# A two-layer fusion network on one core: who normalises the rows for routing, where expert numbers are loaded, and the order at the head of layer two

## The chip, the cores and the metric

One Trainium2 chip, one of its NeuronCores. The metric is the device time of one execution in microseconds (us). The work is shared by TensorE (PE), VectorE (DVE), ScalarE (ACT), GpSimd (POOL) and the queue of SyncE (SP), each of which runs its own list of instructions in order and waits on semaphores.

## The reference, cut to what matters

```
h = tokens(x, W) ++ txt                            # B=8 batches, T=164 tokens, D=256
h = h + attn0(layernorm(h), ...)                   # layer one: decayed linear attention, 16 heads
xf = layernorm(h).reshape(B*T, D)
logits = xf @ gate_w.T; top 2 of 8 experts, softmax of the two logits
h = h + shared(xf) + sum over the 2 experts of comb * (silu(xf @ wg[e].T) * (xf @ wu[e].T) @ w_down[e].T)
h = h + attn1(layernorm(h), ...)                   # layer two: softmax attention with distance decay
h = h + gelu(layernorm(h) @ w1 + b1) @ w2 + b2, times the sum of the two top gates
```

A layer norm is `(x - mean) / sqrt(var + eps)` along D. Everything is float32 at the outside; large products of the second half are made as three float16 products of a high and a low part.

## The kernel before, in words

There is no scheduler: each engine's order is written out by hand, and semaphores (`wait_ge`, `since`) tie the lists together. `h` stays in SBUF as 82 rows x (8 batches x 2 token halves x 256).

**Stage 1, attention of layer one** (about 20 to 168 us of the profile). One step for each batch b, a software pipeline: in step b the scores and mixes of batch b are computed, the norm, gate, keys, queries and values of batch b+1 are prepared, and batch b-1 gets its output projection, the residual (DVE L1445), the statistics of its second norm (`stats2`, DVE L1454 to L1458, gives `mv2`), the reciprocal deviation (`norm2`, ACT L1093 and L1095), the normed rows `x2s` (`normed2`, DVE L1467 and L1468), their transposes (`turn2`, PE L551), a copy to SBUF (`turned2`, ACT L1102 into `x2Ts`) and the routing logits (`route`, PE L561). `x2s` also goes to DRAM as `rows_in`, from which rows are gathered by expert later. In steps 1 to 4 ACT also rounds a quarter of the expert down weights to float16 (`down_high`, "the down cast", ACT L1138), and POOL then computes its low part (`down_low`, L1982). PE's order in a step ends with: values of b+1 (L492), scores (L513), `mix` (L526), `turn2(b-1)`, scores (L513), `route(b-1)`; the next step starts with `turn` (L456), scores (L513), `gate_in` (L463). The last two `turn2` are in step 7 and, for batch 7, in the transition behind it, among the products of the shared expert (L623).

**Transition** (168 to 200 us). DVE works out a plan: which tokens go to which of 28 tiles of 128 rows, and which expert each tile uses (`texpi`).

**Stage 2, the expert tiles** (200 to 309 us). For each tile j PE does `turn_x(j+1)` (L673), `up(j)` (12 products, L685), `turn_hidden(j-1)` (L694) and `down(j-2)` (9 products, L702). The expert of a tile is a number read from `texpi` into a register of PE (`expert(j)`, L677) ahead of `up` and of `down`. Tiles 11 to 26 run in a loop on PE (L734) of 4 rounds of 4 tiles; `before` is the number for `down(j-2)`, `after` the one handed on to the next tile.

**Head of layer two** (309 to about 360 us). Products of the shared expert for its groups 2 and 3 (`shared_up` L623, `shared_down` L632, whose results DVE adds to `h` in `shared_add`, L1543) lie among the start of attention 1. In `step1(b)` there are 12 units u: PE forms logits (`logits1`, L802), DVE adds the decay and takes the minimum (`least`, L1731), ACT takes exponentials (`probs`, L1272), PE transposes them (`turn_probs`, L812), and DVE and ACT copy the transposes in turn (`probs_turned`, L1744 and L1284). Between the units lie the norm of batch b+1 (`stats` DVE L1699 to L1703, `norm1` ACT L1233 and L1235, `normed` DVE L1709 and L1710, `turn1` PE L760), its keys, queries and values, and the end of batch b-1. `first_keys` (DVE L1866) builds the masked keys of batch 0. In `step1(0)` both halves of `shared_down(3, ...)` stand behind the second unit and write bank 6 and 7, which `turn_probs` needs next; so PE waits there for the semaphore `s_hsh` (h_shared), 2 for each of the four groups, until DVE has added both. POOL gathers and combines the expert rows of each batch (L2058, L2074 to L2078).

The rest (360 to 599 us) is attention 1 and the feed-forward part, in which only names of semaphore counts change.

## Time and profile before

| what | us |
|---|---|
| median of 3 runs | 613.46 |
| lowest and highest of them | 605.43, 613.68 |
| the profiled execution, own time | 601.33 |
| its span, first to last instruction | 599.5 |
| mean granted TensorE clock in it | 0.962 of full speed |

The profiled execution is one execution, quicker than all three timed ones. Its span leaves out 1.8 us around the instructions. Below, times inside the kernel are counted from the start of the span. In a timeline row the first number is the start, the second the length; the brackets at the end hold the idle time of that engine just before and what ended it. PE is the matmul side of TensorE.

### The profile page before, as it was taken

Reading aid. Unit: us, or ns where it says so; the run is one execution under the profiler, and the core shown is the slowest. Engines: PE = TensorE matmul, PEld = TensorE weight load, DVE = VectorE, ACT = ScalarE, POOL = GpSimd, SP = SyncE. Lnnn points to the kernel's source line nnn. Section 1 sums busy time; section 2 is a strip of 40 time slices with the busy share of each in tenths; the row PEclk is TensorE's granted clock in tenths of the full one; section 3 lists DMA queues with packets and bytes.
Section 4 is the critical chain, followed back from the end, with each engine's and each line's share of the span. In section 5 each row is a group of like instructions: output and inputs, shape, how many; then the busy total and the mean of one; then the engine's idle time right before and its main releaser. Section 6 shows DMA issues by size and latency. Waiting matters only on the chain.

```text
span 599.5 us, 14028 instructions
## 1 busy us (share of the span) xinstructions
PE 534.0 (89%) x4608; PEld 395.9 (66%) x4609; DVE 383.8 (64%) x1263; ACT 324.5 (54%) x979; POOL 240.9 (40%) x252
## 2 busy tenths in 40 slices
PE   6769888888988999899999878999998999888996
PEld 4547666666665677666666556777775877665774
DVE  0456676766357794444434577888886788648753
ACT  2456667555231463233322287888886788748330
POOL 4163566744001464596508873553562030003000
PEclk9789999899798999999999889999997899998999
DMA  7346100000185126222111010110110001000002
GB/s 219 98 136 212 45 25 23 23 11 13 31 326 201 56 67 217 66 63 74 43 42 52 27 34 14 33 46 25 33 48 16 11 12 24 1 24 2 1 27 64
DMA packets 25351, 37.24 MB, mean 62 GB/s; under 512 B 8654, under 2 KB 19638, under 8 KB 24446
## 3 DMA queue, kind: packets, MB, share of 16 engines
q1 hardware_dynamic: 19580, 21.36, 11.7%
q0 software_dynamic: 2880, 6.82, 4.1%
q10 hardware_dynamic: 2836, 8.37, 4.0%
q8 instruction: 29, 0.48, 0.4%
q14 instruction: 26, 0.21, 0.1%
HBM read 26.19 MB, written 6.36 MB: 54 GB/s over the span
## 4 chain that ended last, share of the span: by engine, by line
PE 61%; DVE 16%; issue 7%; ACT 7%; DMA 2%; DVEq 1%; ACTq 0%; SPq 0%
PE pair L802 6%; PE pair L965 4%; PE pair L685 4%; PE bank L812 4%; PE pair L513 4%; ACT eup L1272 4%; PE bank L702 4%; PE bank L632 3%; PE bank L538 2%; PE pair L864 2%; PE pair L842 2%; DVE eup L1731 2%; PE pair L623 2%; PE bank L932 2%; PE bank L526 2%
## 5 line engine op out<-in xcount | busy, mean ns | idle before, releaser
L1272 ACT ACTIVATE eup<-eup,mn 82x164 f32<-82x164 f32 x256 | 107.8, 423 | 42.7 <-DVE mn L1731 42.7
L1731 DVE CUSTOM_DVE_ANT_0 eup<-pair,qb 82x164 f32<-82x164 f32 x256 | 70.1, 320 | 25.9 <-PE pair L802 22.6
L802 PE MATMUL pair<-edn,eup 128*82 128x492 f16 (+1 forms) x288 | 72.3, 361 | 5.5 <-DVE edn L1866 2.1
L812 PEld LDWEIGHTS bank<-ident,eup 82*82 82x82 f32 x512 | 45.9, 124 | 29.3 <-ACT eup L1272 13.1
L812 PE MATMUL bank<-ident,eup 82*82 82x82 f32 x512 | 54.8, 241 | 9.7 <-ACT eup L1272 6.0
L1272 ACT ACTIVATION_READ_ACCUMULATOR eup<-eup,mn 82x1 f32 x256 | 48.4, 189 | 0.0
L685 PE MATMUL pair<-eup,tiles 128*128 (+1 forms) x252 | 45.5, 326 | 0.0
L513 PE MATMUL pair<-qb,eup 64*82 64x164 f32 x384 | 40.5, 323 | 5.0 <-ACT eup L1083 4.4
L802 PEld LDWEIGHTS pair<-edn,eup 128*82 128x82 f16 x288 | 30.2, 120 | 20.4 <-issue 6.9
L1438 DVE COPY_PREDICATED eup<-cmask,pair 82x656 f32<-82x656 int32 x32 | 29.1, 908 | 22.6 <-PE pair L513 22.4
L2058 POOL DMA_INDIRECT tiles<-routed_out,slot x32 | 31.4, 983 | 28.4 <-DMA routed_out<-tiles 19.8
L1957 POOL TENSOR_TENSOR eup<-eup 128x82 f32<-128x82 f32 (+3 forms) x32 | 18.1, 593 | 60.5 <-DVE eup L1411 60.5
L1994 POOL DMA_INDIRECT tiles<-rows_in,owner x14 | 14.1, 1006 | 61.3 <-DVE owner L1618 41.0
L2097 POOL TENSOR_TENSOR h<-h,rows 82x512 f32<-82x512 f32 x8 | 10.1, 1267 | 69.0 <-DVE xn L1710 69.0
L513 PEld LDWEIGHTS pair<-qb,eup 64*82 64x82 f32 x384 | 26.6, 152 | 13.3 <-issue 8.6
L1197 ACT ACTIVATE tiles<-pair 128x384 f32<-128x384 f32 x28 | 13.8, 491 | 36.5 <-PE pair L685 18.2
L685 PEld LDWEIGHTS pair<-eup,tiles 128*128 128x128 f16 x252 | 24.4, 98 | 13.2
L1192 ACT CAST tiles<-bank 128x256 f16<-128x256 f32 x28 | 10.4, 372 | 39.1 <-PE bank L673 39.1
L1967 POOL TENSOR_TENSOR eup<-eup 128x82 f32<-128x82 f32 (+3 forms) x32 | 26.6, 863 | 8.0 <-ACT eup L1068 8.0
L2074 POOL TENSOR_SCALAR tiles<-tiles,gatew 82x256 f32<-82x256 f32 x28 | 25.4, 915 | 10.9 <-DMA tiles<-routed_out,slot 10.8
L1744 DVE COPY eup<-bank 82x492 f32<-82x492 f32 (+1 forms) x48 | 28.9, 602 | 0.0
L2108 POOL CAST tiles<-x2T 128x656 f16<-128x656 f32 x4 | 2.9, 728 | 54.8 <-PE pair L932 54.8
(287 smaller groups left out, 1304.3 us busy)
## 6 DMA issues: line engine op xcount, KB each, us to landing
eup<-in_eup ACTq DMA_DIRECT2D x4, 1536.0 KB, 12.2
routed_out<-tiles SPq DMA_DIRECT2D x28, 128.0 KB, 1.7
x2T<-x2Ts SPq DMA_DIRECT2D x15, 164.0 KB, 2.3
eup<-in_w SPq DMA_DIRECT2D x2, 1024.0 KB, 8.3
eup<-in_edn SPq DMA_DIRECT2D x2, 768.0 KB, 10.3
tiles<-in_edn SPq DMA_DIRECT2D x2, 768.0 KB, 14.7
rows_in<-x2s SPq DMA_DIRECT2D x8, 160.0 KB
out<-h SPq DMA_DIRECT2D x8, 160.0 KB
```

Source lines behind the costliest of these rows:

```text
L513: last = mm(pair[PAIR[half][n]][0:TT, g, 0:GH * 2 * CH].rearrange("p (j v c) -> p j v c", v=2, c=CH)[:, :, v, :], kr[p][rows, half, COFF[r ...
L685: last = mm(bank[1 + 2 * p + half][:, 0:HALF], xgTp[p][:, kx, c, :], eupc[:, bass.ds(e * (2 * KC * UN) + (c * 2 * UN + kw * UN + half * HA ...
L702: last = mm(bank[6][:, 0:D], rhTp[p][:, kx, k, :], ednc[:, k, bass.ds(e * (2 * DN) + kw * DN, DN)], start=(k == 0 and i == 0), stop=(k == ...
L802: last = mm(bank[4 + u % 2][0:TT, 0:w * T], q1[p][:, kw, half, t * TT:(t + 1) * TT], kb[p][:, kx, half, n:n + w, :], start=(i == 0), stop= ...
L812: last = nc.tensor.transpose(bank[6 + u % 2][0:TT, (kt * w + i) * TT:(kt * w + i + 1) * TT], ring[u % 4][0:TT, i, kt * TT:(kt + 1) * TT], ...
L1272: ins = acte(ring[u % 4][0:TT, i, :], ring[u % 4][0:TT, i, :], ACT.Exp, scale=-1.0, bias=mn[:, col:col + 1], accum_out=rsum[p][:, col:col ...
L1438: v.copy_predicated(asb[half][0:TT, int(t), :, TT * t:TT * (t + 1)].rearrange("p (g j) c -> p g j c", g=2), cmask[:, :, :].rearrange("p a ...
L1731: ins = v.tensor_tensor_reduce(out=ring[u % 4][0:TT, i, :], in0=bank[4 + u % 2][0:TT, i * T:(i + 1) * T], in1=fade[t][:, half * HH + n + i ...
L1744: v.tensor_copy(pT[half][0:TT, :, n:n + w, t * TT:(t + 1) * TT], bank[6 + u % 2][0:TT, 0:NT * w * TT].rearrange("p (k h q) -> p k h q", k= ...
L1967: ins = g.tensor_tensor(kr[p][:, :, COFF[r]:COFF[r] + n], ek[:, :, COFF[r]:COFF[r] + n], ksb[:, :, 0:n], ALU.mult)
L2058: g.indirect_dma_start(yg[b % 2][:, t, k, :], None, ys_dram, bass.IndirectOffsetOnAxis(ap=slot[:, k, NT * b + t:NT * b + t + 1], axis=0)). ...
L2074: c.add(g.tensor_scalar(rows[:, t, k, :], rows[:, t, k, :], gatew[:, k, i:i + 1], None, ALU.mult))
```

## The change

Four things, on ACT, DVE and PE:

1. `norm2` on ACT also negates the means and multiplies them by the reciprocal deviations (`nmean2`, three small instructions more), and `normed2` moves from DVE to ACT: two ACTIVATE with Identity, `x * rstd + (-mean * rstd)`, with scale and bias from SBUF columns. They stand right behind `norm2`, ahead of the copies of the values and of the scores. In the transition they stand ahead of the table load.
2. In steps 1 to 4 ACT's down cast comes behind `turned2` instead of ahead of it.
3. In PE's loop over tiles one expert number is loaded at the head of a round instead of three; the other two are loaded in the first and second tile of the round, between the products of `up` and the transposes.
4. Head of layer two: `shared_down(3, 0)` is issued ahead of `step1(0)` on PE. On DVE the statistics and the norm of batch 1 come up into unit 1, around `shared_add(3, 0)` and ahead of `shared_add(3, 1)`; ACT's `norm1(1)` follows. DVE's addition of the value bias of batch 0 goes from unit 3 to unit 4.

```diff
             def norm2(b):
+                c = Chain(act, ach2, 5 * b)
                 act.wait_ge(s_mv2, b + 1)
-                acte(lnv2[:, :], mv2[:, :, 1], ACT.Ln, bias=EPSC[0:TT, 0:1]).then_inc(ach2, 1)
-                act.wait_ge(ach2, b + 1)
-                acte(rstd2[:, :], lnv2[:, :], ACT.Exp, scale=-0.5).then_inc(s_rstd2, 1)
+                c.add(acte(nmean2[:, 0, :], mv2[:, :, 0], ACT.Identity, scale=-1.0))
+                c(acte(lnv2[:, :], mv2[:, :, 1], ACT.Ln, bias=EPSC[0:TT, 0:1]))
+                c(acte(rstd2[:, :], lnv2[:, :], ACT.Exp, scale=-0.5))
+                for t in range(NT):
+                    c.add(acte(nmean2[:, 1, t:t + 1], nmean2[:, 0, t:t + 1], ACT.Identity, scale=rstd2[:, t:t + 1]))
+                c.wait()
+                c.step(5)
+
+            def normed2(b):
+                since(act, s_x2Tps, b)
+                since(act, s_x2all, 32 * b)
+                for t in range(NT):
+                    ins = acte(x2s[:, t, :], h4[:, b, t, :], ACT.Identity, scale=rstd2[:, t:t + 1], bias=nmean2[:, 1, t:t + 1])
+                ins.then_inc(s_x2, 1)
...
                 if not first:
                     norm2(b - 1)
+                    normed2(b - 1)
                 if not final:
                     values(b + 1, 1 - p)
                 plain(b, 1)
+                if not first:
+                    turned2(b - 1)
                 if down is not None:
                     down_high(down)
-                if not first:
-                    turned2(b - 1)
...
             norm2(B - 1)
+            normed2(B - 1)
             nc.scalar.preload_act_table_set("silu_and_others")
             turned2(B - 1, final=True)
...
-            def normed2(b):
-                c = Chain(dve, vch2, 4 * b + 3)
-                ht = htile(b)
-                dve.wait_ge(s_rstd2, b + 1)
-                since(dve, s_x2Tps, b)
-                since(dve, s_x2all, 32 * b)
-                c.add(v.tensor_scalar(x2s[:, 0, :], ht[:, 0, :], mv2[:, 0, 0:1], rstd2[:, 0:1], ALU.subtract, ALU.mult))
-                v.tensor_scalar(x2s[:, 1, :], ht[:, 1, :], mv2[:, 1, 0:1], rstd2[:, 1:2], ALU.subtract, ALU.mult).then_inc(s_x2, 1)
-                c.step(1)
...
             with pe.Fori(NE // 4, RT // 4 - 1) as i:
-                e = [expert(4 * i + 1), expert(4 * i + 2), expert(4 * i + 3)]
+                e = [None, None, expert(4 * i + 3)]
                 for n in range(4):
                     e.append(tile_step(4 * i + 3 + n, (3 + n) % 4, e[n + 2], e[n], more=n < 3))
...
                     logits1(b, p, u, first)
                     if first and u == 1:
-                        shared_down(GR - 1, 0)
                         shared_down(GR - 1, 1)
                         pe.wait_ge(s_hsh, 2 * GR)
...
             values1(0, 0)
             values1(0, 1)
+            shared_down(GR - 1, 0)
             step1(0, 0, first=True)
...
                         if u == 1:
                             first_keys(1)
-                            for q in range(2):
-                                shared_add(GR - 1, q)
-                        elif u == 3:
+                            stats(1, nch, s_mv1, st, mv, s_comb)
+                            shared_add(GR - 1, 0)
+                            dve.wait_ge(s_rstd1, 2)
+                            dve.wait_ge(s_xT1ps, 1)
+                            normed(1, nch, s_xn1, mv, rstd, xn)
+                            shared_add(GR - 1, 1)
+                        elif u == 4:
                             values1(0, 0)
```

The rest of the diff renumbers semaphore counts; `stats2` on DVE gets one more wait, for `x2s` of the batch before.

**Order on ACT, middle of a step of stage 1** (one with a down cast). `lnv`, `rstd`, `nmean` are small columns, `vz` the values, `eup<-pair` the scores, `xnT` the transposed rows of the next batch. Before:

```order
L1093 ACTIVATE lnv<-mv,eps_column 82x2 [waits mv2_ready]
L1095 ACTIVATE rstd<-lnv 82x2 [waits act_chain2]
L1076 COPY vz_0<-bank 82x16x16 [waits pv_ps,v_ps]
L1076 COPY vz_1<-bank 82x16x16
L1083 COPY eup<-pair 82x8x82 [waits pv_ps,scores_ps]
L1138 CAST edn<-eup 128x6x256
L1102 COPY x2Ts<-bank 128x328 [waits logits_ps,x2T_all,x2T_ps]
L1035 COPY xnT<-bank 128x328 [waits v_ps,xT_ps]
```

After:

```order
L1095 ACTIVATE nmean<-mv 82x2 [waits mv2_ready]
L1096 ACTIVATE lnv<-mv,eps_column 82x2
L1097 ACTIVATE rstd<-lnv 82x2 [waits act_chain2]
L1099 ACTIVATE nmean<-nmean,rstd 82x1 [waits act_chain2]
L1099 ACTIVATE nmean<-nmean,rstd 82x1
L1107 ACTIVATE x2s<-h,nmean,rstd 82x256 [waits x2_all,x2T_ps,act_chain2]
L1107 ACTIVATE x2s<-h,nmean,rstd 82x256
L1077 COPY vz_0<-bank 82x16x16 [waits pv_ps,v_ps]
L1077 COPY vz_1<-bank 82x16x16
L1084 COPY eup<-pair 82x8x82 [waits pv_ps,scores_ps]
L1115 COPY x2Ts<-bank 128x328 [waits logits_ps,x2T_all,x2T_ps]
L1152 CAST edn<-eup 128x6x256
```

Five instructions have come in ahead of the copies of values and scores, and the cast has gone behind the copy of the transposes.

**Order on PE, the head of a round of the tile loop.** `texpi` holds the expert numbers. Before:

```order
L734 ISA
L677 TENSOR_LOAD texpi
L677 ISA x3
L677 TENSOR_LOAD texpi
L677 ISA x3
L677 TENSOR_LOAD texpi
L677 ISA x2
L670 ISA
L673 MATMUL bank<-ident,tiles 128x128 [waits xgT_parts,xg_in0]
```

After:

```order
L735 ISA
L678 TENSOR_LOAD texpi
L678 ISA x2
L671 ISA
L674 MATMUL bank<-ident,tiles 128x128 [waits xgT_parts,xg_in0]
```

Two of three loads have left the head; in the first and in the second tile two loads now stand together between the last product of `up` and the first transpose of `turn_hidden`, where one stood.

**Order on DVE, behind unit 1 of step1(0).** `edn<-eup,heads` are the masked keys, `h<-h,bank` is `shared_add`. Before:

```order
L1866 TENSOR_TENSOR edn<-eup,heads 128x1312 [waits k1_parts,k1_buffers]
L1866 TENSOR_TENSOR edn<-eup,heads 128x1312
L1543 TENSOR_TENSOR h<-h,bank 82x512 [waits shared_down_ps] x2
L1731 ISA eup,mn<-pair,qb 82x164 [waits logits1_ps]
L1731 ISA mn 82x1
```

After:

```order
L1876 TENSOR_TENSOR edn<-eup,heads 128x1312
L1704 BN_STATS st<-h 82x6 [waits combined]
L1704 BN_STATS st<-h 82x6
L1707 BN_AGGR mv<-st 82x2 [waits dve_norm_chain]
L1708 BN_AGGR mv<-st 82x2
L1548 TENSOR_TENSOR h<-h,bank 82x512 [waits shared_down_ps]
L1714 TENSOR_SCALAR xn<-h,mv,rstd 82x256 [waits xT1_ps,rstd1]
L1715 TENSOR_SCALAR xn<-h,mv,rstd 82x256
L1548 TENSOR_TENSOR h<-h,bank 82x512 [waits shared_down_ps]
L1736 ISA eup,mn<-pair,qb 82x164 [waits logits1_ps]
L1736 ISA mn 82x1
```

The statistics and the norm of batch 1, which stood further down in units 2 and 3, are now ahead of the second `shared_add`.

## Rows read from the trace of the kernel before

**Rows 1.** The page, the chain that ended last, by engine.

```profile
PE 61%; DVE 16%; issue 7%; ACT 7%; DMA 2%; DVEq 1%; ACTq 0%; SPq 0%
```

**Rows 2.** Line L1468, second half of `normed2`: min/median/max in ns, and a waiter.

```profile
L1468 DVE TENSOR_SCALAR x2s<-h,mv,rstd x8: 402/1361/1361, 61.1 to 172.3; 82x256 f32<-82x256 f32 x4, 82x256 f32 x4
...
  PE bank L551: 9.8, 6
```

**Rows 3.** Timeline of one step of stage 1, 92 to 100 us.

```profile
93.07 0.30 ACT L1093 ACTIVATE lnv<-mv,eps_column 82x2 f32<-82x2 f32 x1 [1.28 <-DVE mv L1458]
...
93.40 0.20 ACT L1095 ACTIVATE rstd<-lnv 82x2 f32<-82x2 f32 x1
...
94.20 1.05 PE L526 MATMUL bank<-eup,vz 128*32 128x164 f32 x32
...
94.92 1.47 ACT L1138 CAST edn<-tiles 128x1536 f16<-128x1536 f32 x1
95.35 1.33 POOL L1973 TENSOR_TENSOR qb<-eup,gmask 128x656 f32<-128x656 f32 x1
95.47 1.36 DVE L1468 TENSOR_SCALAR x2s<-h,mv,rstd 82x256 f32 x1
...
96.88 0.50 PE L551 MATMUL bank<-ident,x2s 82*128 82x82 f32 x4 [1.63 <-DVE x2s L1468]
...
97.42 0.43 ACT L1102 COPY x2Ts<-bank 128x328 f32<-128x328 f32 x1 [1.02 <-PE bank L551]
...
98.03 0.75 PE L561 MATMUL bank<-gw,x2Ts 128*82 128x8 f32 x8
...
99.16 0.43 ACT L1035 COPY xnT<-bank 128x328 f32<-128x328 f32 x1 [1.30 <-PE bank L456]
```

**Rows 4.** Groups by line: ACTIVATE with a bias column (mean ns behind the busy us).

```profile
L1255 ACT ACTIVATE eup<-bank,qkb 128x164 f16<-128x164 f32 x16 | 5.4, 387 | 3.0 <-PE bank L769 3.0
```

**Rows 5.** Timeline of step 7 and the transition, 161 to 175 us.

```profile
161.95 0.30 ACT L1093 ACTIVATE lnv<-mv,eps_column 82x2 f32<-82x2 f32 x1 [4.36 <-DVE mv L1458]
...
163.49 0.47 PE L551 MATMUL bank<-ident,x2s 82*128 82x82 f32 x4 [0.77 <-issue]
...
171.94 1.28 ACT L1165 ACT_TABLE_LOAD   x1
...
173.60 0.45 PE L551 MATMUL bank<-ident,x2s 82*128 82x82 f32 x4
174.09 0.43 ACT L1102 COPY x2T<-bank 128x328 f32<-128x328 f32 x1 [0.86 <-PE bank L551]
```

**Rows 6.** Timeline of PE in the tiles, 228 to 306 us.

```profile
228.70 0.38 PE L673 MATMUL bank<-ident,tiles 128*128 128x128 f32 x2
...
272.31 0.41 PE L673 MATMUL bank<-ident,tiles 128*128 128x128 f32 x2 [0.91 <-issue]
...
305.97 1.15 PE L702 MATMUL bank<-edn,tiles 128*128 x9 [0.35 <-issue]
```

**Rows 7.** Timeline of the head of layer two, 334 to 349 us.

```profile
334.02 1.60 PE L802 MATMUL pair<-edn,eup 128*82 128x492 f16 x6 [2.14 <-DVE edn L1866]
...
335.42 6.88 PE L632 MATMUL bank<-shared_w,eup 128*82 128x256 f32 x24
...
336.58 1.58 DVE L1866 TENSOR_TENSOR edn<-eup,heads 128x1312 f16<-128x1312 f16 x2
...
343.08 0.61 PE L802 MATMUL pair<-edn,eup 128*82 128x328 f16 x3 [0.78 <-DVE h L1543]
...
344.39 0.75 DVE L1699 BATCH_NORM_STATS2 st<-h 82x6 f32<-82x256 f32 x2
...
348.31 0.50 PE L760 MATMUL bank<-ident,xn 82*128 82x82 f32 x4 [1.63 <-DVE xn L1710]
```

**Rows 8.** Windows: bounds, length, PE, PEld, DVE, ACT, POOL busy, then PEclk.

```profile
147.00:150.00 3.00, 1.14 (x34) 0.90 (x35) 2.78 (x3) 0.76 (x2) 3.00 (x3) 1.00 0.03 5
150.00:159.00 9.00, 9.00 (x76) 6.27 (x75) 1.97 (x3) 1.57 (x3) 0.91 (x1) 0.62 0.13 37
```

More of the change, by code:

```diff
@@ L158, in early_fusion_kernel @@
         rstd2 = sb("rstd2", [TT, NT])
+        nmean2 = sb("nmean2", [TT, 2, NT])
         x2s = sb("x2s", [TT, NT, D])
@@ L1305, in step1 @@
                         turned4(b - 2)
+                    if first and u == 1:
+                        norm1(1)
                     if not final:
-                        if u == 2:
+                        if u == 2 and not first:
                             norm1(b + 1)
@@ L1447, in stats2 @@
             def stats2(b):
-                c = Chain(dve, vch2, 4 * b)
+                c = Chain(dve, vch2, 3 * b)
                 ht = htile(b)
+                since(dve, s_x2, b)
                 dve.wait_ge(s_h1, b + 1)
@@ L1494, in step @@
                     queries_masked(b + 1, 1 - p)
-                if not first:
-                    normed2(b - 1)
                 if not (last or final):
@@ L1528, in _ @@
             stats2(B - 1)
-            normed2(B - 1)
             dve.wait_ge(s_al, 2)
@@ L1693, in stats @@
             def stats(b, chain, done, st_, mv_, src):
-                c = Chain(dve, chain, 4 * (B + b))
+                c = Chain(dve, chain, 4 * b + (3 if chain is vch2 else 4) * B)
                 ht = htile(b)
@@ L1706, in normed @@
             def normed(b, chain, done, mv_, rstd_, dst):
-                c = Chain(dve, chain, 4 * (B + b) + 3)
+                c = Chain(dve, chain, 4 * b + 3 + (3 if chain is vch2 else 4) * B)
                 ht = htile(b)
@@ L1793, in normed4 @@
             def normed4(b):
-                dve.wait_ge(s_rstd2, B + b + 1)
+                dve.wait_ge(s_rstd2, b + 1)
                 since(dve, s_x2Tps, B + b)
@@ L1807, in step1 @@
                             first_keys(1)
-                            for q in range(2):
-                                shared_add(GR - 1, q)
-                        elif u == 3:
+                            stats(1, nch, s_mv1, st, mv, s_comb)
[5 more added lines that the diff above has]
+                        elif u == 4:
                             values1(0, 0)
-                    if not final:
+                    if not (first or final):
                         if u == 2:
@@ L1818, in step1 @@
                             normed(b + 1, nch, s_xn1, mv, rstd, xn)
-                        elif u == 5:
+                    if not final:
+                        if u == 5:
                             turned1(b + 1)
```

2 lines of the change are left out of this document (1 added, 1 removed).

## The prediction

> **What bounds the kernel now.** I read the page's chain first, then the waits and groups by line, then the timeline of the three places that the change touches, then windows for the clock. PE makes 61% of the chain that ended last, DVE 16%, and 7% is "issue", time in which an engine waited for nothing that the profile shows [rows 1]. So PE's gaps are what can be won, and each part of the change aims at one.
>
> In stage 1, PE waited for L1468, the second half of `normed2`, in six steps, 9.8 us in all [rows 2]. One step shows why [rows 3]: `mix` (L526) is over at 95.25, but the transposes L551 start at 96.88, after a gap of 1.63 us. L1468 takes 1.36 us there, and 0.40 at its shortest, where POOL is idle [rows 2]. POOL's L1973 ends at 95.35 + 1.33 = 96.68, and L1468 ends at 96.83, 0.15 later: DVE's instruction is held until POOL's is over. The Trainium skill (GPSIMD Engine Reference, Specifications) says that GpSimd's SBUF interfaces are shared with VectorE and that instructions in a 2-port mode contend. The rows agree.
>
> In the tile loop PE has a gap of 0.91 us at the head of a round, with nothing that it waits for [rows 6]; there are four such heads. At the head of layer two it waits 2.14 us for the masked keys, then 0.78 for `shared_add`, then 1.63 for the normed rows of batch 1 [rows 7].
>
> **Part 1, `normed2` on ACT, the six steps.** From L1093's start at 93.07, ACT now does: the negated mean and the logarithm, overlapping, 0.41 (0.30 for L1093 and 0.11 more); the exponential, 0.03 + 0.20 [rows 3]; two 82x1 ones with a scale column, 0.03 + 0.20 + 0.30; then the two of 82x256. Such an ACTIVATE is not in this trace. The nearest row is 387 ns for 164 elements with one column [rows 4]; from the 0.30 of L1093 with a column and the 0.20 of L1095 without, one more column costs 0.10, and 92 more elements, at (387 - 300) / 162 = 0.54 ns each, 0.05. That is 0.54 us; I take 0.55 each, 1.1 for both. Bounds: 0.39 each, with nothing for size and column, and 0.75 each, double the row. The sum is 0.41 + 0.23 + 0.53 + 0.03 + 1.1 = 2.3 us, so `x2s` is ready at 95.37. From ACT's end to PE's start pass 0.18 us (97.42 + 0.43 = 97.85, then 98.03) [rows 3]: the transposes start at 95.55 instead of 96.88, 1.33 earlier.
>
> Not all of that is kept. The copies of values and scores, which took from 93.60 to 94.92 [rows 3], now come behind the normed rows, 95.37 to 96.70. The copy of the transposes (L1102), ready at 95.55 + 0.54 = 96.09, waits for them: 96.67 instead of 97.42. So `route` comes 0.75 us earlier, and with it all that PE queues behind it: `turn`, the scores of the next step, `gate_in`. The down cast of 1.47 us is then over at 96.67 + 0.43 + 1.47 = 98.57; L1035 would want to start at 99.16 - 0.75 = 98.41 [rows 3], so in the four steps with a cast 0.16 is lost again. Sum: 4 x 0.59 + 2 x 0.75 = 3.9 us gained. DVE loses 2.3 us of work per step; the norm of the next batch slides into the same place under POOL and becomes the one held until 96.83, but PE wants it only at 97.8, and that hides it. Bounds: nothing gained if ACT is 0.75 us slower than computed; 6 x 1.33 = 8.0 if the copies cost nothing.
>
> The Trainium skill (ScalarE: Activation LUTs, Rules for kernel authors) speaks against the move: multiplies and adds belong on VectorE. Without POOL DVE's pair takes 0.8 us by these rows against 1.1 plus the three small ones on ACT. By its figures (section "What ACT_TABLE_LOAD costs": 186 ns, 0.833 ns per element, 93 ns per pointer operand) one ACTIVATE of 256 would be an estimated 0.585 us, about what the rows give.
>
> **Part 1, where POOL is idle.** In step 7 and in the transition L1468 took 0.40 us, so the rule holds there. In step 7 L1093 starts at 161.95; `x2s` would come at 161.95 + 2.3 = 164.25 and the transposes at 164.4 instead of 163.49 [rows 5]; nothing else fills PE: 0.9 lost. In the transition ACT's pair began 0.55 us ahead of the table load at 171.94; 171.39 + 2.3 = 173.7, and PE is busy until 173.60 [rows 5], so 0.3 is lost there; but the table load of 1.28 now stands behind the normed rows and ends at 174.97, and L1102, at 174.09 before, waits for it: 0.9 lost, on the way to the plan and all tiles. Together 1.8, bounds 0.9 and 2.8. Stage 1 net: -3.9 + 1.8 = -2.1 us.
>
> **The clock.** In 147 to 150 us PE was busy 1.14 of 3.00 us, and in 150 to 159 the granted clock was 0.62 of full, a mix of the levels of 1.2 and 2.4 GHz, PE busy throughout [rows 8]. At full speed that work would take 9 x 0.62 = 5.6 us, so the episode costs up to 3.4. A gap of PE stood ahead of it that the change makes shorter, so I count 1.0 gained and keep both ends, +3.4 and -3.4, as the fall may come elsewhere.
>
> **Part 2, expert numbers.** The gap is 0.91 with three loads and a branch; one load ahead of L673 in the unrolled tiles makes none (228.70) [rows 6]. The one load that shows stands between short transposes and L702 and leaves 0.35 idle. Per round two loads go from the head; if one load takes 0.35 to 0.6, the gap shrinks by 0.7 to all of it. The two loads moved stand behind the twelve products of `up`, where one load already made no gap; the second might show with some 0.1. I take 0.75 per round, 4 rounds: -3.0 us. Bounds: 0 (the branch is the gap), and 4 x 0.91 = 3.6, all of it. What is late next is PE itself.
>
> **Part 3, head of layer two.** `shared_down(3, 0)`, half of 24 products, fills the 2.14 wait: at full clock about 2.6 us, so the first logits come some 0.45 later, at 334.45. The other half ends near 338.7. DVE then sets the end. From the first logits to its masked keys were 336.58 - 334.02 = 2.56, so these start at 337.0 and take 1.58; then the statistics, 0.75 and some 0.4 for the two aggregates, the first `shared_add`, 0.7 of the 0.78 that PE waited for one, the norm, 0.8 (ACT's pair hides behind the addition), and the second addition, 0.7 [rows 7]. That ends at 341.95, against the 343.08 at which PE went on: 1.1 earlier; with POOL holding a norm instruction 0.5. The norm of batch 1 is then done, and its 1.63 wait goes, as do the 1.15 and 0.8 of DVE from units 2 and 3: `turn1(1)`, at 348.31 before, could come up to 3.3 earlier. Against it PE now idles 3.3 us from 338.7 to 341.95, more than the 1.86 us (3.00 - 1.14) ahead of the low clock in [rows 8], and the three units of products and transposes behind it, about 4 us, would cost up to 3.4 more at the low level, of which I count 1.3. I take -2.0; bounds +1.0 and -3.5.
>
> **The sum** against the profiled execution: -2.1 - 1.0 - 3.0 - 2.0 = -8.1 us, 601.3 to 593.2. The median of the runs is 613.46, 12 us above that execution; the same saving on it gives 605.4. A measurement of this kernel can tell about 2% from no change, some 12 us: I expect a gain that is near or below that.
>
> **Rivals.**
> A, the clock decides. Fewer gaps in stage 1 and the loop let whole episodes of low clock go: two like that of [rows 8], 2 x 3.4, beside the other terms -7.1, make -14: 599.5. For it: the three terms all cut PE's idle time. Against it: the loop already runs at full clock, and part 3 makes a new gap.
> B, the gains are eaten. The load is not what costs at the loop's head (0 instead of -3.0), and the head of layer two only moves the wait to DVE's chain (0 instead of -2.0): -3.1, that is 610.4. For it: DVE's chain of 7.5 us there; against it: one load alone makes no gap.
> C, slower: ACT's chain becomes the bound of every step. Values, scores' copy and the copy for `route` all stand behind it. If it takes 3.8 us instead of 2.3, `route` comes 0.75 later than before; the point from which it decides is 3.05. Then the six steps cost 6 x 0.75 = 4.5, the last two 2 x (0.9 + 1.5) = 4.8; with parts 2 and 3, -5.0, that is +4.3: 617.8. Against it: no ACTIVATE in the trace is dear enough.
> D, the change doesn't remove the wait, since PE waits for another engine there. The waits name L1468 alone [rows 2], so this is in B.
>
> **How the numbers follow.** Chances: forecast 0.55 (600 to 609.5), A 0.22, B 0.17, C 0.06. Faster by over 2% (below 601.2) comes from most of A and a little of the forecast: 0.26. Slower by over 2% (above 625.7) needs C and more: 0.03. The rest, 0.71, is within 2%. The range from 596 to 613.5 takes in most of A and B and leaves C out.
>
> **What would show it.** Right: L551 with a gap of about 0.3 us instead of 1.63 in steps 1 to 6, and step 7's gap longer by about 0.9; L1102 of batch 7 right behind the table load; the gap at the head of a round under 0.3; a 3 us gap of PE ahead of the third unit's logits, and `turn1(1)` without a wait on DVE. Wrong: x2s instructions over 0.75 us, a gap at L694 in the first two tiles of a round as long as what the head gave back, or a span that moved mostly where the granted clock differs.

## The result, and the profile after

The changed kernel takes 584.76 us (median of 4 runs, 582.05 to 587.24), the kernel before 609.44 beside it (604.45 to 613.68). The ratio is 0.963, with a 95% interval of 0.954 to 0.973. I had forecast 605.4 us, a gain of 8; the median fell by 24.7, outside the range.

The profiled execution of the changed kernel has a time of its own of 582.05 us, a span of 580.2 and a mean granted clock of 0.975; before it was 601.33, 599.5 and 0.962. The two traces differ by 19.3 us. The start times of the same products of TensorE in both say where:

| place in the program | forecast | trace, after - before | of it, low clock at most |
|---|---|---|---|
| start, up to `turn` of batch 1 (nothing changed there) | 0 | -1.6 | +0.1 |
| steps 1 to 6 of stage 1, clock included | -3.9 - 1.0 | -9.1 | -1.8 |
| step 7 and transition | +1.8 | +1.7 | 0 |
| tiles | -3.0 | -1.2 | 0 |
| head of layer two | -2.0 | -3.4 | -3.4 |
| turn of VectorE's loop of layer two | 0 | -6.8 | -5.1 |
| end of layer two, tail | 0 | +1.1 | +1.6 |

The last column is an estimate from windows of 3 us: the sum of 3 x (1 - granted clock) over the stretch in one trace, less the same in the other. So some 8.6 of the 19.3 us lie where the two traces differ in the clock, and which stretch a trace loses to it is in part chance, as the repeats below show. At the head it can be all of the 3.4: the trace of before ran there at a low clock in two places, the changed one nowhere. Window of before (bounds, length, busy time of PE, PEld, DVE, ACT, POOL, then the granted clock):

```profile
336.00:339.00 3.00, 3.00 (x10) 1.89 (x9) 2.16 (x8) 2.47 (x12) 2.65 (x2) 0.58 0.23 63
```

The steps first. Waits of TensorE, 45 to 150 us, changed kernel (engine and line, what it waited for: us, times, longest):

```profile
PE pair L514 <- ACT eup L1084: 1.8, 5, 0.4
PE bank L562 <- ACT x2Ts L1115: 1.4, 6, 0.2
```

The 9.8 us of [rows 2] are gone; 1.4 have come in, for the copy of the transposes. The 1.8 for the scores' copy were there before. Timeline of one step (start, us, engine, line), answering to [rows 3]:

```profile
88.87 0.20 ACT L1095 ACTIVATE nmean<-mv 82x2 f32<-82x2 f32 x1 [1.27 <-DVE mv L1476]
...
89.84 2.17 POOL L1983 TENSOR_TENSOR qb<-eup,gmask 128x656 f32<-128x656 f32 x1
...
90.00 1.05 PE L527 MATMUL bank<-eup,vz 128*32 128x164 f32 x32
90.04 1.10 ACT L1107 ACTIVATE x2s<-h,nmean,rstd 82x256 f32<-82x256 f32 x2
...
90.79 1.37 DVE L1408 TENSOR_SCALAR xn<-h,mv,rstd 82x256 f32 x1
...
91.19 0.50 PE L552 MATMUL bank<-ident,x2s 82*128 82x82 f32 x4
...
91.56 0.71 ACT L1084 COPY eup<-pair 82x656 f32<-82x656 f32 x1
92.15 0.44 ACT L1115 COPY x2Ts<-bank 128x328 f32<-128x328 f32 x1
92.48 1.49 ACT L1152 CAST edn<-tiles 128x1536 f16<-128x1536 f32 x1
...
92.64 0.75 PE L562 MATMUL bank<-gw,x2Ts 128*82 128x8 f32 x8 [0.23 <-ACT x2Ts L1115]
```

ACT's chain runs from 88.87 to 91.14, 2.27 us (forecast 2.3), the two ACTIVATE of 256 elements take 0.55 each, and the transposes start 0.14 us behind the end of `mix` instead of 1.63. DVE's norm of the next batch is now the instruction held by POOL (1.37 us), and nobody waits for it. From one step's transposes to the next's pass 15.97 us instead of 17.16, where the clock is full.

Step 7 and the transition, timeline, answering to [rows 5]:

```profile
150.90 0.47 PE L552 MATMUL bank<-ident,x2s 82*128 82x82 f32 x4 [1.59 <-issue]
...
163.50 1.28 ACT L1180 ACT_TABLE_LOAD   x1
...
163.54 0.50 PE L552 MATMUL bank<-ident,x2s 82*128 82x82 f32 x4
...
164.80 0.43 ACT L1115 COPY x2T<-bank 128x328 f32<-128x328 f32 x1
...
165.28 0.75 PE L562 MATMUL bank<-gw,x2T 128*82 128x8 f32 x8 [1.24 <-ACT x2T L1115]
```

The gap grew from 0.77 to 1.59, and the copy stands right behind the table load. The tiles, timeline of TensorE, answering to [rows 6]:

```profile
231.51 0.41 PE L674 MATMUL bank<-ident,tiles 128*128 128x128 f32 x2 [0.26 <-issue]
...
234.55 0.52 PE L695 MATMUL pair<-ident,tiles 128*128 128x128 f32 x3 [0.68 <-issue]
...
238.46 0.52 PE L695 MATMUL pair<-ident,tiles 128*128 128x128 f32 x3 [0.24 <-issue]
```

The head of a round gave back its gap, and 0.24 to 0.68 us of it came again ahead of the transposes in the next two tiles. The gap of the first round was twice as long before as that of [rows 6]:

```profile
242.18 0.41 PE L673 MATMUL bank<-ident,tiles 128*128 128x128 f32 x2 [1.86 <-issue]
```

The head of layer two, timeline and windows, answering to [rows 7]:

```profile
324.15 1.41 PE L803 MATMUL pair<-edn,eup 128*82 128x492 f16 x6
325.40 2.75 PE L633 MATMUL bank<-shared_w,eup 128*82 128x256 f32 x12
...
331.39 0.61 PE L803 MATMUL pair<-edn,eup 128*82 128x328 f16 x3 [3.24 <-DVE h L1548]
...
334.22 0.45 PE L761 MATMUL bank<-ident,xn 82*128 82x82 f32 x4
```

```profile
327.00:330.00 3.00, 1.15 (x6) 0.52 (x4) 2.82 (x7) 2.23 (x11) 2.14 (x1) 1.00 0.19 51
330.00:333.00 3.00, 1.61 (x14) 1.28 (x15) 2.14 (x8) 0.20 (x1) 2.18 (x3) 1.00 0.04 16
333.00:345.00 12.00, 9.80 (x96) 7.12 (x98) 8.79 (x50) 11.51 (x50) 9.06 (x10) 1.00 0.15 40
```

The gap of 3.24 us is there as computed (3.3), batch 1's transposes (L761) wait for nothing, and the clock stayed at 1.00 behind the gap.

What I had not priced stands in the trace of before, where VectorE turns its loop over layer two's steps (the loop has two rounds, so it turns once; L1731 is the first instruction of step 5), timeline and windows of before:

```profile
452.34 0.41 DVE L1710 TENSOR_SCALAR x2s<-h,mv,rstd 82x256 f32 x1
...
455.49 0.32 DVE L1731 CUSTOM_DVE_ANT_0 eup<-pair,qb 82x164 f32<-82x164 f32 x1 [2.74 <-issue]
...
456.37 0.61 PE L802 MATMUL pair<-edn,eup 128*82 128x328 f16 x3 [2.04 <-DVE mn L1731]
```

```profile
453.00:456.00 3.00, 1.33 (x13) 0.87 (x11) 0.51 (x5) 0.26 (x1) 0.00 (x0) 1.00 0.02 5
456.00:459.00 3.00, 1.78 (x13) 1.44 (x14) 2.87 (x17) 2.65 (x12) 0.00 (x0) 0.83 0.01 3
459.00:468.00 9.00, 9.00 (x67) 6.28 (x67) 5.46 (x28) 4.94 (x23) 1.27 (x1) 0.50 0.06 19
```

VectorE stood still for 2.74 us and waited for nothing that the profile shows, TensorE waited 2.04 us for it, and then worked nine microseconds at the lower level (0.50 is 1.2 GHz). At the same place the changed kernel has no stall, and the clock is 1.00:

```profile
439.44 0.33 DVE L1736 CUSTOM_DVE_ANT_0 eup<-pair,qb 82x164 f32<-82x164 f32 x1 [0.25 <-PE pair L803]
```

```profile
443.00:452.00 9.00, 8.90 (x100) 6.68 (x99) 8.01 (x41) 8.12 (x36) 1.28 (x1) 1.00 0.06 19
```

### The profile page after: what moved, and what is told of

It reads as the page before. It is cut to its first block, busy times and chain, and to the rows that moved or that the text cites. A ratio compares the mean times of both kernels' runs of the same rounds, so it can differ in the third digit from the quotient of the medians.

```text
span 580.2 us, 14052 instructions
## 1 busy us (share of the span) xinstructions
PE 526.4 (91%) x4608; PEld 390.3 (67%) x4609; DVE 377.4 (65%) x1247; ACT 336.2 (58%) x1019; POOL 240.4 (41%) x252
## 4 chain that ended last, share of the span: by engine, by line
PE 58%; DVE 13%; ACT 8%; issue 7%; DMA 7%; SPq 4%; DVEq 0%; ACTq 0%
PE pair L803 6%; PE pair L966 5%; PE pair L686 5%; PE bank L813 4%; PE bank L703 4%; ACT eup L1287 3%; DMA tiles<-in_edn 3%; PE bank L633 3%; DMA h<-in_txt 3%; PE bank L539 2%; DVE eup L1736 2%; PE pair L865 2%; PE pair L843 2%; PE pair L514 2%; PE bank L933 2%
## 5 line engine op out<-in xcount | busy, mean ns | idle before, releaser
L1736 DVE CUSTOM_DVE_ANT_0 eup<-pair,qb 82x164 f32<-82x164 f32 x256 | 69.9, 319 | 18.6 <-PE pair L803 18.0
L803 PE MATMUL pair<-edn,eup 128*82 128x492 f16 (+1 forms) x288 | 69.4, 350 | 4.4 <-DVE h L1548 3.2
L813 PEld LDWEIGHTS bank<-ident,eup 82*82 82x82 f32 x512 | 44.2, 121 | 29.0 <-ACT eup L1287 14.2
L813 PE MATMUL bank<-ident,eup 82*82 82x82 f32 x512 | 53.2, 237 | 9.9 <-ACT eup L1287 5.7
L803 PEld LDWEIGHTS pair<-edn,eup 128*82 128x82 f16 x288 | 29.5, 117 | 18.2 <-issue 4.2
L1967 POOL TENSOR_TENSOR eup<-eup 128x82 f32<-128x82 f32 (+3 forms) x32 | 18.1, 595 | 48.6 <-DVE eup L1428 48.6
L1212 ACT ACTIVATE tiles<-pair 128x384 f32<-128x384 f32 x28 | 13.8, 491 | 36.5 <-PE pair L686 18.2
L2107 POOL TENSOR_TENSOR h<-h,rows 82x512 f32<-82x512 f32 x8 | 10.2, 1274 | 58.8 <-DVE xn L1715 58.8
L1977 POOL TENSOR_TENSOR eup<-eup 128x82 f32<-128x82 f32 (+3 forms) x32 | 24.0, 782 | 8.0 <-ACT eup L1069 8.0
```

The source lines that it names most:

```text
L803: last = mm(bank[4 + u % 2][0:TT, 0:w * T], q1[p][:, kw, half, t * TT:(t + 1) * TT], kb[p][:, kx, half, n:n + w, :], start=(i == 0), stop= ...
L813: last = nc.tensor.transpose(bank[6 + u % 2][0:TT, (kt * w + i) * TT:(kt * w + i + 1) * TT], ring[u % 4][0:TT, i, kt * TT:(kt + 1) * TT], ...
L1736: ins = v.tensor_tensor_reduce(out=ring[u % 4][0:TT, i, :], in0=bank[4 + u % 2][0:TT, i * T:(i + 1) * T], in1=fade[t][:, half * HH + n + i ...
L1977: ins = g.tensor_tensor(kr[p][:, :, COFF[r]:COFF[r] + n], ek[:, :, COFF[r]:COFF[r] + n], ksb[:, :, 0:n], ALU.mult)
```

## The experiments

Times are medians; a ratio is against the kernel before on the same chip. "Cost of the clock" is the sum of 3 x (1 - granted clock) over the windows of 3 us of a stretch. It is what the stretch could have been shorter by at most.

**One part at a time.** `norm_only` has parts 1 and 2 of the change (norm on ScalarE, cast later), `loads_only` the loads and `head_only` the head of layer two; the edits are those of the diff.

`norm_only`. 

> The kernel before with the first part alone: ScalarE normalises layer one's rows for routing and the down cast comes later; loads and head of layer two as before. Theory S (each part is worth what the two traces show at its place): the steps of layer one come every 16.0 to 16.2 us instead of 17.15, the 1.6 us gap of TensorE ahead of batch t-1's transposes is gone in steps 1 to 6 and the turn of the last batch costs 2 to 3 us of it; 5 to 8 us faster than before in all. Theory C (the clock decided, the parts are small): steps of 16.5 us and 3 to 4 us faster as I forecast, and the rest of the 24 us only in executions where the granted clock stays up. On the 2.7 us stall of VectorE at the end of its loop of layer two and the clock of 0.50 behind it: if the layout of VectorE's program makes it (19 instructions fewer here, as in the changed kernel), it is absent and the kernel is 12 to 15 us faster; if it is chance or comes of the time of arrival, it may be there.

588.79 us, ratio 0.969 (0.963 to 0.975), 16.7 us faster. The waits are those of the changed kernel (1.4 us for the copy), the steps come every 15.97 us, and there is no stall of VectorE. That is theory S with the stall gone, by a little more than the 12 to 15 us expected.

`loads_only`. 

> The kernel before with only the expert numbers loaded between products. Theory S: as in the two traces, 0.4 us a round less, 1.2 us in all, since the loads that stood together at the loop's head (1.86 us of gap) now each show 0.24 to 0.68 us ahead of a down product. My forecast was 3.0 us. VectorE's program is as before: if its layout makes the 2.7 us stall at the end of the loop of layer two, the stall is in this profile again, and the low clock behind it.

604.86 us, ratio 0.999 (0.995 to 1.003). Against before, TensorE gained 1.04 us between the last tile ahead of the loop and the end of the loop. The stall is there. Timeline of VectorE:

```profile
452.83 0.33 DVE L1731 CUSTOM_DVE_ANT_0 eup<-pair,qb 82x164 f32<-82x164 f32 x1 [2.77 <-issue]
```

`head_only`. 

> The kernel before with only the head of layer two in the new order. Theory S: from the first transposes of layer two to the second batch's, 3.5 to 4.5 us less, since the waits for the normalised rows and the values go and the 3 us gap ahead of the third unit's logits doesn't lower the clock. My forecast was 2.0 us with the clock lowered behind that gap. VectorE's program has as many instructions as before at the loop of layer two: if the layout makes the 2.7 us stall, it is there.

606.67 us, ratio 1.003 (0.998 to 1.008). From batch 0's transposes to batch 2's it is 2.2 us shorter than before, where I expected 3.5 to 4.5, and the time didn't fall; its profiled execution (612.96 us, the slowest of its twelve) lost up to 15.4 us to the clock in the steps of stage 1, whose program is that of before. The stall is there:

```profile
464.01 0.33 DVE L1733 CUSTOM_DVE_ANT_0 eup<-pair,qb 82x164 f32<-82x164 f32 x1 [2.62 <-issue]
```

**The stall: layout or chance?** VectorE's program has 19 instructions fewer ahead of this loop after the change. Three kernels move the loop and nothing else, with semaphore increments (`settle`) where VectorE waits for its input: 19 on the changed kernel, 9 on it, and 40 on the kernel before.

```diff
+            for _ in range(19):
+                settle()
             dve.wait_ge(s_txt, 32)
```

`after_pad19`. 

> The changed kernel with 19 semaphore increments on VectorE at its start, where it waits for its input, so that the loop of layer two stands at the same places of its program as in the kernel before. If the layout makes the 2.7 us stall at the loop's end and the low clock behind it, both are back and the kernel is 5 to 8 us slower than the changed one (590 to 592 us); if not, 582 to 587 us.

590.88 us, ratio 0.972 (0.966 to 0.978), 14.6 us below before; the changed kernel was 24.7 and, run again, 23.6 below. Its six runs (587.87 to 593.98) all lie above the ten of the changed kernel (581.36 to 587.62), but the repeat was on another chip, and its ratio, 0.971, hardly differs; the firm evidence is in the traces. The stall is back, and the stretch around it takes 30.6 us instead of 22.1:

```profile
444.10 0.33 DVE L1738 CUSTOM_DVE_ANT_0 eup<-pair,qb 82x164 f32<-82x164 f32 x1 [2.74 <-issue]
```

`before_pad40`. 

> The kernel before with 40 semaphore increments on VectorE where it waits for its input: nothing else. Four kernels with the loop of layer two at instructions 803 to 1098 of VectorE's program (counted in the built program) show the 2.6 to 2.8 us stall at the loop's turn, two with it at 784 to 1079 don't. Theory P (pages): the stall comes when those 296 instructions touch three pages of 256 instructions, which with these two facts puts a page's start at 824 to 842; here the loop starts at 843, so no stall, the low clock behind it is gone too, and the kernel is 5 to 8 us faster than before (ratio 0.987 to 0.992). Theory N (any number of pads, or fewer instructions on VectorE, decides): the stall stays and the time is that of before.

599.17 us, ratio 0.989 (0.981 to 0.997): 9.2 us faster than before in the medians, some 7 by the ratio, by 40 increments that compute nothing. No stall; from 451 to 460 us the clock is 1.00, and the same stretch is 6.8 us shorter than before:

```profile
448.67 0.33 DVE L1733 CUSTOM_DVE_ANT_0 eup<-pair,qb 82x164 f32<-82x164 f32 x1 [0.73 <-PE pair L802]
```

```profile
451.00:460.00 9.00, 8.30 (x99) 6.42 (x92) 7.99 (x42) 7.95 (x35) 2.80 (x3) 1.00 0.10 26
```

`after_pad9`. 

> The changed kernel with 9 semaphore increments on VectorE at its start: the loop of layer two at 793 to 1088. It lies between the place without the stall (784) and the one with it (803). Theory P: stall or none, by where the page's start lies (stall if it is at 824 to 832, none if at 833 to 842); with the stall 5 to 8 us slower than the changed kernel, without it the same. A stall of another length, or a smaller one, would speak against pages.

593.95 us, ratio 0.979 (0.969 to 0.988), 14.4 us below before, 9 to 11 above the changed kernel's medians, more than the 5 to 8 expected. The stall is there, and longer; I had written that another length would speak against the theory of pages. Windows behind it:

```profile
444.42 0.32 DVE L1738 CUSTOM_DVE_ANT_0 eup<-pair,qb 82x164 f32<-82x164 f32 x1 [3.88 <-issue]
```

```profile
444.00:447.00 3.00, 1.27 (x5) 0.64 (x6) 2.53 (x16) 1.72 (x8) 0.00 (x0) 0.51 0.01 3
447.00:462.00 15.00, 15.00 (x100) 11.63 (x99) 8.64 (x42) 8.67 (x36) 1.27 (x1) 0.50 0.04 12
```

So the stall goes with the loop's place, not with the change: 19 increments bring it, 40 take it away. All eighteen traces of this study agree: where the loop, 296 instructions long, starts at instruction 793 or 803 of VectorE's program, it stalls at its turn (six kernels, 2.6 to 3.9 us); where it starts at 784 or 843, it doesn't (twelve). The Trainium skill (Runtime: NRT & Kernel Launch, Instruction fetch mechanics) says that instructions are fetched in blocks of 256 and that a taken branch to a target outside the current window of two pages has to wait for a fetch. An estimate by that rule: a page would start at 824 to 832, and the stalling loops are those that touch three pages. The traces fit it at all four places. But the start of the page was itself fitted to three of them, so only 843, forecast before it ran, was a test; the 3.88 us at 793 against 2.62 to 2.77 at 803 are not explained by it, and the fetch itself shows in no trace. What is shown is the effect of the place; the cause behind it is argued.

**Which half of part 1 gains?**

`cast_late_only` makes this edit in ScalarE's `step` of the kernel before; `norm_cast_early` is `norm_only` with these lines in the old order.

```diff
-                if down is not None:
-                    down_high(down)
                 if not first:
                     turned2(b - 1)
+                if down is not None:
+                    down_high(down)
```

`cast_late_only`. 

> The kernel before with the down cast of ScalarE behind its copy of x2T, the rows still normalised by VectorE. Theory R (the rows' normalising, held by GpSimd, is what the steps wait for): the gap of 1.3 to 1.9 us ahead of the transposes stays in steps 1 to 6 and the step's period stays at 17.1 us; 0 to 0.3 us a step. Theory D (the cast's place is part of the gain): 0.3 to 0.5 us a step less, since the router's logits don't wait for a copy behind a 1.3 us cast. The stall on VectorE is there (loop at 803 to 1098).

602.85 us, ratio 0.988 (0.977 to 1.000). `norm_cast_early`. 

> The changed first part with the down cast ahead of the copy of x2T, as in the kernel before. Theory R: the gap ahead of the transposes is gone, the step takes 16.1 to 16.5 us. Theory D: the copy of x2T comes 1.4 us later in steps 1 to 6 (the six with a cast), TensorE waits for it ahead of the router's logits by 0.6 to 1.4 us, and the step is back at 16.7 to 17.1 us. No stall on VectorE (loop at 784 to 1079).

598.99 us, ratio 0.984 (0.973 to 0.995), without the stall. Waits of TensorE, 45 to 150 us, the first kernel and then the second:

```profile
PE bank L551 <- DVE x2s L1468: 7.9, 5, 1.6
```

```profile
PE bank L562 <- ACT x2Ts L1115: 6.6, 5, 1.6
```

Neither alone shortens a step. Where the clock was full in both traces, the cast moved alone gives 17.16 us, and the norm moved alone 17.35: the wait for the rows becomes one for the copy, which stands behind the cast. In the kernel before, the cast ran while everybody waited for VectorE and cost nothing; with the rows early it is what is late next. Both theories were half right: the cast's place gives nothing by itself, and once the norm is moved it is worth 1.4 us (17.35 to 15.97). `norm_cast_early` is still 9.4 us below before in the median with steps no shorter; what it has in common with `before_pad40` is that the stall is gone.

**The rest of the gains.** Four kernels on one chip.

`after_again`. 

> The changed kernel unaltered, for a second trace beside the next three on one chip. 582 to 588 us; no stall on VectorE; steps of layer one 16.0 us; the place and number of the stretches at the low clock may differ from the first trace (there at 150 to 159 and 504 us).

582.74 us, ratio 0.971 (0.965 to 0.977). The gaps are at the same places, the stretches of low clock only in part: that of 150 to 159 us in the first trace is absent, and one follows the gap at the head of layer two, behind which the first trace kept its full clock (timeline and window):

```profile
331.69 1.04 PE L803 MATMUL pair<-edn,eup 128*82 128x328 f16 x3 [3.47 <-DVE h L1548]
```

```profile
333.00:336.00 3.00, 3.00 (x15) 2.12 (x14) 2.00 (x11) 1.10 (x5) 2.84 (x3) 0.50 0.00 0
```

```diff
                 up(j, p, e)
                 if before is None:
                     before = expert(j - 2)
-                after = expert(j + 1) if more else None
                 turn_hidden(j - 1, 1 - p)
                 down(j - 2, p, before)
+                after = expert(j + 1) if more else None
```

`after_spread`. 

> The changed kernel with the load of the next tile's expert number behind the down products, so that no two of the loads stand together except at one place a round. In the traces one load alone costs TensorE nothing, two together 0.24 to 0.38 us (0.68 the first time), three together 0.91. Theory A (a load is hidden when it stands alone): the gaps ahead of the transposes of the hidden rows go and the loop takes another 1.5 to 2.3 us less than in the changed kernel. Theory B (each load costs about 0.3 us wherever it stands): the gaps only move, within 0.5 us.

582.51 us, ratio 0.969 (0.963 to 0.976). In the loop it gained 2.46 us against before where the changed kernel gained 1.07: 1.4 more, a little below what theory A said. The gaps at L695 are gone, and what is left stands ahead of L674, timeline of TensorE:

```profile
237.68 0.41 PE L674 MATMUL bank<-ident,tiles 128*128 128x128 f32 x2 [0.46 <-issue]
...
241.55 0.41 PE L674 MATMUL bank<-ident,tok 128*128 128x128 f32 x2 [0.20 <-issue]
...
270.46 0.41 PE L674 MATMUL bank<-ident,tok 128*128 128x128 f32 x2 [0.16 <-issue]
```

`head_down_late`: `shared_down(GR - 1, 0)` back ahead of `shared_down(GR - 1, 1)`. 

> The changed kernel with the first half of the last shared down product back behind the second unit's logits; the rest of the new head stays. Theory V (VectorE's order, with the rows normalised in the second unit and the values later, is what gained 3.3 us): the 3.24 us gap ahead of the third unit's logits shrinks by the 2.7 us of the product that now stands in it, but VectorE's chain starts earlier too; second batch's transposes within 0.8 us of the changed kernel. Theory F (the filler's place is part of the gain): VectorE's add of that product waits for TensorE and the rows come later; 1.5 to 3 us of the 3.3 us are lost.

581.48 us, ratio 0.967 (0.961 to 0.973). Timeline of TensorE:

```profile
322.44 2.65 PE L803 MATMUL pair<-edn,eup 128*82 128x492 f16 x6 [2.16 <-DVE edn L1876]
...
324.89 5.74 PE L633 MATMUL bank<-shared_w,eup 128*82 128x256 f32 x24
...
331.40 0.61 PE L803 MATMUL pair<-edn,eup 128*82 128x328 f16 x3 [0.77 <-DVE h L1548]
...
334.24 0.45 PE L761 MATMUL bank<-ident,xn 82*128 82x82 f32 x4
```

It started this stretch 1.4 us earlier than the changed kernel and lost that to a low clock (0.71 in 321 to 324 us) in it, so the equal starts of L803 and L761 are partly luck. What holds is that the gap fell from 3.24 to 0.77 and the time isn't worse: the filler's place is worth nothing that shows, VectorE's order is what gains, as theory V had it.

`after_spread` makes that edit in `tile_step`. `best1` has the loads as there, batches 6 and 7 normalised by VectorE with the old `normed2` (ScalarE does only the logarithm and the exponential for them), and 53 increments, so that the loop starts at 843.

```diff
+                if final:
+                    normed2(b - 1)
                 masked(b, 1, DIAG1)
...
             stats2(B - 1)
+            normed2(B - 1)
```

> The changed kernel with three things more: the loads spread as in the run before; batches 6 and 7 normalised for routing by VectorE again (it is idle there and GpSimd isn't at work), which should take 0.6 to 0.9 us off the 1.59 us gap in step 7 and 0.9 off the last batch's chain; and 53 semaphore increments on VectorE at its start, so that its loop of layer two starts at instruction 843, where the kernel before with 40 of them had no stall. 3 to 4 us faster than the changed kernel where the clock is the same; if the increments themselves cost or the chain isn't the bound, the same as it.

582.32 us, ratio 0.969 (0.965 to 0.974). The trace shows each gain at its place: the loop -2.58 us, step 7's gap halved, and the stretch behind it 1.1 us shorter.

```profile
152.06 0.47 PE L552 MATMUL bank<-ident,x2s 82*128 82x82 f32 x4 [0.79 <-issue]
```

Its profiled execution took 578.08 us, the lowest of any here, but its eight runs reach up to 583.67, and by the median it can't be told from the changed kernel: the 3 to 4 us expected did not come in time. Span times mean granted clock, a rough measure of the work at full clock, is 561 to 564 us in its runs and 566 to 567 in the repeat of the changed kernel; what it gained there it lost to the clock. The increments cost nothing that shows.

**Do the parts add up?** Alone they made 16.7 less, 0.6 less and 1.2 more, together 16.1, against 23.6 to 24.7 for the whole. So the parts again, beside the first one.

`norm_again`. 

> The kernel with the first part alone, again, as the base for the next two on one chip: 586 to 591 us.

588.93 us, ratio 0.970 (0.965 to 0.974).

`norm_head`. 

> The first part and the new head of layer two, loads as before. Theory G (the head's gain is real and was covered by scatter of the clock in the kernel with the head alone): 2.5 to 3.5 us less than the first part alone. Theory Z (the head gives nothing in time, as alone): within 1 us of it.

585.65 us, ratio 0.966 (0.961 to 0.970): 3.3 below the base.

`norm_loads`. 

> The first part and the loads between products, head as before. Theory G: 1.1 us less than the first part alone, which its times can hardly tell, and -1.1 in the trace between the loop's first and last round. Theory Z: nothing.

586.54 us, ratio 0.966 (0.961 to 0.970): 2.4 below the base.

`head_pad40`: the new head and the 40 increments on the kernel before. 

> The kernel before with the new head and with 40 semaphore increments on VectorE, so that its loop of layer two starts at instruction 843 and the stall is gone. Theory G: the stall's 7 to 9 us and the head's 2.8 together, 595 to 597 us (ratio 0.982 to 0.986). Theory Z: the stall's alone, 598 to 600 us (0.987 to 0.991).

599.82 us, ratio 0.976 (0.967 to 0.986), runs from 588.90 to 606.51: its ratio is below both ranges and nearer to theory G's, its median is in Z's. Its trace has the head at 41.56 us against 44.54 in `before_pad40`, 3.0 less, as G has it. On top of the first part the others add up: -18.2 - 3.3 - 2.4 = -23.9. That this meets the 23.6 to 24.7 so closely is partly luck: the 2.4 us of the loads are twice the 1.1 that the traces show in the loop. What loads and head gave beside the old steps is drowned in the scatter of the clock there, which a last table shows. Cost of the clock in the steps (45 to 150 us) and behind the loop's turn (435 to 480 us), in us:

| kernels (profiled executions) | steps | loop's turn |
|---|---|---|
| before | 1.7 | 5.1 |
| loads_only | 1.7 | 3.4 |
| head_only | 15.4 | 5.1 |
| cast_late_only | 5.1 | 3.4 |
| norm_cast_early | 6.8 | 0 |
| before_pad40, head_pad40 | 5.1, 1.7 | 0 |
| after_pad19, after_pad9 | 0, 0 | 6.8, 10.2 |
| after, after_again, norm_only, norm_head, norm_loads, after_spread, head_down_late | 0 | 0 |
| norm_again, best1 | 1.7, 1.7 | 0 |

The seven kernels whose steps still have a wait of 1.3 us or more lost 5.4 us to the clock in them on average (3.7 without `head_only`), the eleven without it 0.3. That is one trace of each kernel. And only the kernels with the stall lost any at the loop's turn.

## Why the prediction was wrong, by its steps

**What bounds the kernel.** TensorE's gaps were rightly read as what can be won, but I looked at gaps only where the change touches the text. The 2.74 us stall of VectorE in the trace of before carried no line of the diff and had no term and no rival. This is the step that failed: the term for VectorE's program outside the edited places stood at nothing, and the runs showed 6.8 us in the traces and 7 to 9 in time (`before_pad40`), 5.1 of the 6.8 being time at the low clock behind the stall. That the change takes instructions out of VectorE's program ahead of a loop was plain from the order of its instructions. Which way that would cut was not: 10 fewer would have left it, as the place 793 shows.

**Part 1, six steps: right mechanism, the term mis-sized.** Forecast 0.75 us a step (0.59 with a cast), measured 1.19 at full clock, 17.16 - 15.97, so about 7 instead of 3.9. ACT's chain was right to 0.03 us. Two sizes were not. The hand-overs from ACT to PE that I took at 0.18 us were 0.05 in both cases (91.14 to 91.19, 92.59 to 92.64). The 0.18 of [rows 3] were no hand-over: L561 there has no wait, PE was still at the scores L513. The copies, put at 1.33 us, took 1.11 up to L1115's start (91.04 to 92.15), the first 0.10 of it under the second ACTIVATE. And the cast behind L1115 cost the next step nothing of the 0.16.

**Part 1, step 7 and transition: right.** +1.8 forecast, +1.7 between the first two traces. Both lose up to 5.1 us to the clock in this stretch, at different places in it; between `loads_only` and `norm_only`, which have none from step 6's to step 7's transposes, step 7 alone costs 1.1. `best1` took 0.8 of it back, and 1.1 in the transition.

**The clock: right direction, too small.** I counted 1.0 and kept 3.4 for one episode. The steps held several: up to 5.4 us on average before, 0.3 after. Rival A (-14, 0.22) was nearest to what came, and its reason held for the steps. So did one of my own signs of being wrong, in part: some 8.6 of the 19.3 us lie where the granted clock differs. In the loop over tiles the clock was full all along, as A's own counter-argument said.

**Part 2, loads: too large, 1.1 instead of 3.0.** A load alone behind `up` was free, as seen before. Two together were not: I allowed 0.1 for the second, and the gap that it made was 0.24 to 0.38, and 0.68 in the first round. The starts of the tiles close the sum. The way into the head of a round became 1.6, 1.2, 1.1 and 1.1 us shorter, 4.9 in all; I had taken 0.91 us for all four gaps, from the one that I showed, while the first was 1.86. The first two tiles of a round, 3.5 us apart before, became 0.3 to 0.9 longer each, 3.8 in all. A half of rival B came true here.

**Part 3, head: right mechanism, the size met partly by luck.** VectorE set the end as computed, a gap of 3.24 us stood where 3.3 was forecast, and `turn1(1)` had no wait. The 3.4 us between the first two traces compare a head with up to 3.4 us of low clock and one with none. Four traces have the new head and full clock throughout (`after`, `after_pad9`, `norm_head`, `head_pad40`), one the old head and full clock (`norm_again`). From batch 0's transposes to batch 1's they take 18.5 to 18.6 us against 21.9: the 3.3 of the forecast. To batch 2's they take 41.5 to 41.9 against 43.7: 2.1 are left, a loss that I had not priced. The 1.3 us for the clock were not paid: over all traces, ten with the new head against eight with the old, the clock cost up to 1.2 us there against 2.3, and the head is 2.7 us shorter on average. Six of the ten do have a low clock there. So the -2.0 was about right by two errors that cancel.

**The median.** I put the saving of one execution on the median of the runs. Since a part of the saving is time at the low clock that most executions of before have and the profiled one (601.33, below the lowest of the four timed runs, 604.45) had less of, the median fell by more than the trace, 24.7 against 19.3. The other runs bear that out: beside `after_again`, span times (1 - mean granted clock) has a median of 29 us in the twelve runs of before and of 14 in the six of the changed kernel, and span times the clock 574 and 567. By this rough estimate some 15 of the 24 us are time at the low clock, among them what follows VectorE's stall, and some 7 are work and waits at full clock.

## What to carry to other kernels

Before pricing a change, list every gap of every engine that ends in "issue", the turns of its loops above all, wherever it is: removing or adding a few instructions ahead of a loop can switch a stall on or off that costs more than the edit, and some increments ahead of the loop, where its engine waits anyway, test it cheaply. A wait that goes leaves whatever hid in its shadow as the next wait, so look for what stands between: here the norm and the cast had to move together. Where runs of one kernel scatter by 2%, compare the starts of the same products in two traces, with the granted clock beside them, before adding up medians.

## What the runs showed of the hardware

VectorE can stop for 2.6 to 3.9 us at the turn of a 296-instruction loop, by the place of the loop in its program alone. Behind such a stop TensorE worked at 1.2 GHz for 7 to 20 us (twice the cost of the clock in the last table). A gap of TensorE doesn't always lower the clock: 3.24 us at 328 to 331 us in the changed kernel left it at 1.00 throughout, the same gap in the second trace of the same kernel (3.47 us) was followed by 0.50, and so was one of 1.58 us at 502 to 504 us in the first trace (timeline and window):

```profile
503.63 1.03 PE L813 MATMUL bank<-ident,eup 82*82 82x82 f32 x6 [1.58 <-ACT eup L1287]
```

```profile
504.00:507.00 3.00, 3.00 (x18) 2.31 (x17) 2.08 (x5) 1.39 (x6) 0.00 (x0) 0.50 0.00 0
```

Why the one and not the other stays open; no run was made for it. It isn't the length of the gap alone: at the same place of the program 3.23 us in `after_spread` was followed by a low clock, 3.24 us in the changed kernel and in `norm_head` was not. A load of a register on TensorE's queue was free when it stood alone behind long products; as the second of two it left a gap of 0.24 to 0.38 us and made the tile 0.3 to 0.5 longer, more in the first round.

GpSimd's work lengthens VectorE's norm of 82x256: 1.36 us beside it, 0.40 without (L1468), and 1.37 against 0.40 (L1408 and L1409 in the changed kernel).
